# A two-layer cross-attention and mixture-of-experts kernel: the step between its layers reordered, and the last expert slot's second product spread over two banks

## The chip, the cores and the metric

One Trainium2 chip, one of its cores. The time is device microseconds from start to end of one execution, the median of several. The core has five engines with queues of their own: TensorE (PE, matrix products, with PEld for its weight loads), VectorE (DVE), ScalarE (ACT), GpSimd (POOL) and SyncE (SP, which here only issues DMAs). Each runs its instructions in the order of the program and stops at a wait for a semaphore.

## The reference, cut to what matters

There are 8 batch elements of 112 tokens by 256 channels, and for each a context of 375 rows. Two layers follow one another, each a cross-attention and then a mixture of 8 experts:

```
x = x + L0_xattn(LN(x), ctx, ctx)       # one head of 256, out @ W.T + b
x = x + L0_ffn(LN(x))                   # 8 experts, one per token (argmax), gelu, scaled by its probability
x = x + L1_xattn(LN(x), ctx)            # 16 heads of 16: q = LN(x) @ Wq.T, k, v from ctx, softmax, @ Wo.T
x = x + L1_ffn(LN(x))                   # 8 experts, two per token, relu, capacity 140 per expert
```

## The kernel before, in words

The program is one instruction list per engine, written out by hand; semaphores order them. Its stages are these.

**First attention, 0 to about 63 us.** The 8 elements run in a pipeline. Beside them the routing for the first experts goes in groups (`ROUTES`, line 50: elements 0-1, 2-3, 4-5, then 6 alone, then 7 alone). For a group DVE finds the best expert (`route_best`, 1596), marks it (`route_hot`, 1615), PE counts ranks (`gate_ranks`, 775), DVE makes a slot position (`route_weight`, 1627; `route_place`, 1634), and POOL scatters the rows to DRAM (`scatter_route`, 549). SP loads the slots of the first experts (`load_slots`, 392) when all scatters have landed.

**Values and keys for the second attention** are products of the context. The value product of an element has three parts; the first two (`values_pair`, 811) fill one PSUM bank, the third (`values_last`, 816) half of another. `JOB_BANKS` (48) names the banks, and the order of the values sets the counts that others wait for. ACT copies them out (1283 to 1295). A key is split into three bf16 pieces: the high piece by ACT (`keys_high`), the rest by DVE (`rest`, 1670), the middle by ACT (`middle`, 1327), the low by DVE (`low`, 1684). SP stores the pieces to DRAM (`store_keys`, 321), then loads them back in another layout as stacks (`load_key_stack`, 334). The queries go the same way (`store_queries`, 327; `load_query_stack`, 341, three DMAs for each element and half). The first pair of elements has its queries split in halves, called `"h"` 0 and 1 in the tables; `"q"` is another pair's.

**First experts, about 74 to 164 us.** For each slot PE turns the tokens (`slot_tokens`, 926), makes the first product (`slot_up`, 953), a key product (`slot_keys`, 979) and the second product (`slot_down`, 967: two halves of 128 output channels, both into bank 5, one count at the end). ACT adds the bias and moves both halves to `yT` (1425 to 1429), PE turns them back (`slot_results`, 987, four transposes and one count), DVE scales them (`slot_results`, 1776) and POOL scatters them (`put_results`, 541). The second layer's experts (about 328 to 396 us) use the same functions, ACT in a loop over pairs of slots.

**The layer step, about 164 to 205 us.** SP reads the experts' rows back (457: elements 0-1, then 2-7, into the tile `gone`, which lies in `w`). DVE adds them to the stream (`queries_add`, 1870), takes moments, and normalises them (`queries_norm`, 1880) with POOL's reciprocal roots (`rsqrt`, 529). PE makes the queries of two elements at a time (`queries`, 1076). The head scores of the second attention (`head_scores`, 1098) start when both stacks of element 0 are there.

**Second attention, about 189 to 307 us.** Steps `i` = 0 to 17 for each element: a head's scores ahead of time (PE), its maximum (DVE, `head_max`, 1977), the maxima split by POOL (`max_parts`, 672) and turned by PE (`maxes_turn`, 1110), then the transposed scores (1115), ACT's exponential, the product with the values. Splits of later keys and queries are hung at fixed steps (2028 to 2047), and so is SP's loading for the element two later (472 to 491).

## Time and profile before

| | us |
|---|---|
| median of the runs | 406.44 (405.38 to 408.37, 3 runs) |
| the profiled execution | 407.64 |
| its span, first to last instruction | 405.9 |

The rows further below are from that one execution. Views by line give what an engine did and for how long; the chain that ended last follows from the last instruction back to what released each piece; waits name who waited for whom; a tile's view gives all instructions on one tensor. Times of day are us from the span's start. A matmul in float32 counts as two instructions in PE's rows. In "x2" or "x4" is the number of instructions merged in a row.

### The profile page before, as it was taken

The numbers are of one execution on the slowest core, as the hardware profiler recorded it, in microseconds if no ns is written. First come the engines' busy times: TensorE is split into PE (matmuls) and PEld (weight loads), VectorE is DVE, ScalarE is ACT, GpSimd is POOL, SyncE is SP. The second block draws the span as 40 slices with busy tenths as digits, with TensorE's granted clock in tenths as the row PEclk, the third lists the DMA queues.
The fourth block names the chain that finished last, engine by engine and source line by source line (L and its number), as shares of the span: only waits on it lengthen the run. The fifth ranks groups of instructions, "written<-read, shape, count | busy, mean of one in ns | idle before, by whom it ended". The sixth has DMA issues, their size and how long they took to land.

```text
span 405.9 us, 8758 instructions
## 1 busy us (share of the span) xinstructions
PE 374.2 (92%) x3264; PEld 317.8 (78%) x3264; DVE 186.4 (46%) x608; ACT 178.4 (44%) x489; POOL 134.4 (33%) x309
## 2 busy tenths in 40 slices
PE   7999889999999999877798999999999899999990
PEld 4766666899999999754577787878877589999980
DVE  4355657632212222168985767776684411122100
ACT  1433334643343334325565556656666223444330
POOL 4634434011111111132441335544534512234422
PEclk9999999999999999999999999999999999999997
DMA  7999231656596999143399976788600128889711
GB/s 249 368 387 415 94 88 48 176 214 238 181 265 212 277 261 226 45 121 99 110 349 213 238 188 158 166 230 205 157 13 16 28 57 308 266 288 285 235 21 14
DMA packets 34398, 76.25 MB, mean 188 GB/s; under 512 B 10913, under 2 KB 22443, under 8 KB 30130
## 3 DMA queue, kind: packets, MB, share of 16 engines
q1 hardware_dynamic: 30482, 70.56, 58.4%
q0 software_dynamic: 3712, 4.73, 5.1%
q8 instruction: 27, 0.44, 0.5%
q10 hardware_dynamic: 160, 0.37, 0.3%
q14 instruction: 17, 0.14, 0.1%
HBM read 61.96 MB, written 14.93 MB: 189 GB/s over the span
## 4 chain that ended last, share of the span: by engine, by line
PE 76%; DMA 7%; DVE 6%; ACT 3%; POOL 2%; issue 2%; SPq 1%; POOLq 0%; ACTq 0%; DVEq 0%
PE bank L975 17%; PE bank L963 17%; PE bank L1108 5%; PE bank L1144 5%; PE bank L1126 4%; PE bank L1129 4%; PE bank L824 3%; PE bank L804 3%; PE bank L746 2%; PE bank L845 2%; PE bank L861 2%; PE bank L870 2%; DVE head_max L1982 2%; DMA query_stack<-query_parts 2%; DMA w<-expert_rows 2%
## 5 line engine op out<-in xcount | busy, mean ns | idle before, releaser
L963 PE MATMUL bank<-queries_rest,w 128*128 128x168 f32 (+1 forms) x512 | 72.1, 295 | 0.7 <-DVE queries_rest L1768 0.7
L1513 ACT ACTIVATE probsT<-bank 125x336 f32<-125x336 f32 x128 | 56.5, 450 | 34.2 <-PE bank L1129 32.3
L1982 DVE TENSOR_REDUCE head_max<-bank 112x1 f32<-112x375 f32 x128 | 65.9, 540 | 9.7 <-PE bank L1108 9.3
L975 PE MATMUL bank<-query_split,w 128*128 128x168 f32 (+1 forms) x512 | 70.1, 295 | 0.0
L975 PEld LDWEIGHTS bank<-query_split,w 128*128 128x128 f32 x512 | 68.3, 190 | 2.0
L963 PEld LDWEIGHTS bank<-queries_rest,w 128*128 128x128 f32 x512 | 68.5, 190 | 1.1 <-issue 1.1
L1419 ACT ACTIVATE query_split<-bank,small 128x168 f32<-128x168 f32 (+1 forms) x128 | 42.8, 386 | 32.6 <-PE bank L963 32.2
L1783 DVE TENSOR_SCALAR xpair<-bank,slot_meta 84x256 f32<-84x256 f32 (+1 forms) x32 | 13.9, 475 | 88.9 <-PE bank L993 88.9
L1108 PE MATMUL bank<-key_stack,query_stack 128*112 128x375 bf16 x128 | 42.5, 339 | 4.2 <-DVE head_max L1982 2.1
L1129 PEld LDWEIGHTS bank<-query_stack,key_stack 128*125 128x125 bf16 x384 | 42.1, 137 | 2.7
L545 POOL DMA_INDIRECT expert_rows<-xpair,slot_ids x16 | 15.1, 942 | 84.5 <-DVE xpair L1783 82.1
L1129 PE MATMUL bank<-query_stack,key_stack 128*125 128x112 bf16 x384 | 41.9, 218 | 0.0
L1126 PE MATMUL bank<-max_T,pick_max 128*125 128x336 bf16 x128 | 40.5, 316 | 0.8 <-ACT max_T L1275 0.7
L601 POOL DMA_INDIRECT out_tokens<-xpair,slot_ids x16 | 23.4, 1463 | 49.5 <-DVE xpair L1783 47.1
L1427 ACT ACTIVATE ctx<-bank,small 128x168 f32<-128x168 f32 (+1 forms) x32 | 10.7, 386 | 59.2 <-PE bank L975 59.2
L533 POOL TENSOR_SCALAR ln_var_eps<-ln_mean_var 112x1 f32<-112x1 f32 x32 | 7.6, 237 | 55.6 <-DVE ln_mean_var L1571 55.5
L1108 PEld LDWEIGHTS bank<-key_stack,query_stack 128*112 128x112 bf16 x128 | 16.2, 130 | 11.6 <-DVE head_max L1982 6.3
L1144 PE MATMUL bank<-probsT,vals 125*17 125x112 f32 x768 | 24.6, 261 | 0.7 <-ACT probsT L1513 0.4
L804 PE MATMUL bank<-weights_T,ctxT 128*125 128x256 f32 x96 | 23.2, 383 | 0.7 <-issue 0.4
L824 PE MATMUL bank<-ctxT,weights_T 128*128 128x375 f32 x64 | 23.0, 487 | 0.0
L1126 PEld LDWEIGHTS bank<-max_T,pick_max 128*125 128x125 bf16 x128 | 17.4, 136 | 5.8 <-ACT max_T L1275 2.2
L535 POOL TENSOR_TENSOR ln_rstd<-ln_var_eps,neg_half 112x1 f32<-112x1 f32 x32 | 19.2, 600 | 2.7
(229 smaller groups left out, 535.6 us busy)
## 6 DMA issues: line engine op xcount, KB each, us to landing
w<-in_L_up SPq DMA_DIRECT2D x16, 1024.0 KB, 5.3
w<-in_L_down SPq DMA_DIRECT2D x16, 1024.0 KB, 6.2
key_stack<-key_parts SPq DMA_DIRECT2D x32, 281.2 KB, 5.3
key_parts<-key_split SPq DMA_DIRECT2D x8, 562.5 KB, 9.0
ctx<-in_ctx_rows SPq DMA_DIRECT2D x8, 384.0 KB, 7.5
key_stack<-key_parts SPq DMA_DIRECT2D x16, 187.5 KB, 5.2
query_stack<-query_parts SPq DMA_DIRECT2D x32, 84.0 KB, 4.0
ctxT<-in_ctx_cols SPq DMA_DIRECT2D x1, 1500.0 KB, 16.3
```

The costliest lines, as they stand in the source:

```text
L601: pool.indirect_dma_start(out=out, out_offset=bass.IndirectOffsetOnAxis(ap=sid[u][0:HALF[1], g:g + 1], axis=0), in_=ytok[u][0:HALF[1], g, ...
L804: return mm(bank[at_bank][0:KP, (j % 2) * D:(j % 2 + 1) * D], ctxT[:, b, c, j * KP:(j + 1) * KP], wT[:, WV, c, :], start=(c == 0), stop=(c ...
L824: return mm(key_bank(b, o)[:, 0:KL], wT[:, WK, c, o * P:(o + 1) * P], ctxT[:, b, c, :], start=(c == 0), stop=(c == 1))
L963: last = mm(bank[1 + q][:, r * CAPS[k]:(r + 1) * CAPS[k]], w1[u][:, c, f * P:(f + 1) * P], xsT[k][u][:, c, :], start=(c == 0), stop=(c == 1))
L975: last = mm(bank[5][:, d * CAPS[k]:(d + 1) * CAPS[k]], w2[u][:, f, d * P:(d + 1) * P], hT[k][:, f, :], start=(f == 0), stop=(f == FC - 1))
L1108: mm(bank[score_bank(n)][0:T, 0:KL], qst[u][g][:, j, :], kst[u][:, h, :], start=True, stop=True).then_inc(S["h_s"], 1)
L1126: mm(dst.rearrange("p (k t) -> p k t", t=T), pick[:, j, :], mT[g][:].unsqueeze(1).to_broadcast([P, KT, T]), start=True, stop=False)
L1129: last = mm(dst[:, k * T:(k + 1) * T], kst[u][:, h, k * KP:(k + 1) * KP], qst[u][g][:, j, :], start=False, stop=(k == KT - 1))
L1144: last = mm(bank[at][r * HW:r * HW + VW, n * T:(n + 1) * T], vals[:, b * KT + j, h, :], probsT[h % (2 * QUAD)][:, j * T:(j + 1) * T], star ...
L1419: last = nc.scalar.activation(hT[k][:, f, :], bank[1 + q][:, r * n:(r + 1) * n], func, bias=col(64 * k + e * FC + f))
L1513: nc.scalar.activation(probsT[i % (2 * QUAD)][:], bank[4 + i % 2][0:KP, 0:KT * T], ACT.Exp, scale=1.0 / HD ** 0.5).then_inc(S["h_exp"], 1)
L1982: v.tensor_reduce(hmax[g][:, j:j + 1], bank[score_bank(b * NH + h)][0:T, 0:KL], axis=AX.X, op=ALU.max).then_inc(S["h_max"], 1)
```

## The change

Seven things change.

1. Element 6's routing is placed before element 7's expert is marked (DVE).
2. The last part of value 2 moves into the start of the first experts (bank 5), the last part of value 3 into the first head scores of the second attention (bank 7), where `maxes_turn` then waits for its copy.
3. The last slot of both expert stages gets `last_down` and `last_results`: each half of the second product has its own bank and count, ACT moves the first while PE makes the second, and the first two transposes do not wait for the second half. ACT's loop in the second stage is cut by its last two slots, which are written out.
4. In the layer step DVE takes query half 0's rest right behind the moments of elements 2 and 3, and puts their normalisations between the splits; ACT takes both high halves before both middles; PE makes half of key 7 ahead of the second pair's queries.
5. Two of the four additions of expert rows move from DVE to POOL, behind the roots of elements 0 to 3.
6. The low pieces of keys 6 and 7 move from the layer step and element 0 to element 2 (steps 7 and 16), their stores from there to element 3.
7. The second of the three DMAs of element 0's first query stack is issued by ACT.

The diff, cut to its core (the renumbered waits are left out):

```diff
-    JOB_BANKS = {..., ("v", 2): (4, 5), ("v", 3): (4, 5),
+    JOB_BANKS = {..., ("v", 2): (5, 5), ("v", 3): (4, 7),
...
# SP
             def load_query_stack(b, g):
                 for i in range(3):
+                    if b == g == 0 and i == 1:
+                        continue
...
             for g in range(DC):
                 load_query_stack(1, g)
-            store_keys(6)
             store_queries(1)
...
                     if b == 0:
-                        store_keys(7)
                         store_queries(2)
                     elif b == 1:
                         store_queries(3)
+                    elif b == 3:
+                        for m in (6, 7):
+                            store_keys(m)
...
# POOL
-            for b in range(B - 2):
+            for b in range(4):
+                rsqrt(2, b)
+            pool.wait_ge(S["x2"], 2)
+            for p in (2, 3):
+                pool.tensor_tensor(x[:, 2 * p:2 * p + 2], x[:, 2 * p:2 * p + 2], gone[:, 2 * p:2 * p + 2], ALU.add
+                                   ).then_inc(S["x2"], 1)
+            for b in range(4, B - 2):
                 rsqrt(2, b)
...
# PE
-            values(2)
+            values_pair(2)
...
+            def last_down(k):
+                n, s = CAPS[k], NE - 1
+                pe.wait_ge(F[k]["w2_in1"], 16 * (NE // 2))
+                for d in range(DC):
+                    for f in range(FC):
+                        if d == 0 and f % 2 == 0:
+                            pe.wait_ge(F[k]["h"], s * 4 + f // 2 + 1)
+                        last = mm(bank[(5, 0)[d]][:, 0:n], w2[1][:, f, d * P:(d + 1) * P], hT[k][:, f, :],
+                                  start=(f == 0), stop=(f == FC - 1))
+                    last.then_inc(F[k]["down"], 1)
+
+            def last_results(k):
...
+                for c in range(DC):
+                    pe.wait_ge(F[k]["yT"], NE + c)
+                    for g in range(2):
+                        last = tr(bank[7 - g][0:m, c * P:(c + 1) * P], yT[k][:, c, g * m:(g + 1) * m], ident[:])
+                        if c:
+                            last.then_inc(F[k]["y_ps"], 1)
...
                     slot_tokens(0, 0, 0, 0)
-                    values_last(3)
+                    pe.wait_ge(S["v_sb"], nth_value(2, 0))
+                    values_last(2)
...
             queries_turn(1)
+            keys(7, 0)
             pe.wait_ge(S["part_r"], nth_split("h", 0))
             queries(1)
-            for o in range(DC):
-                keys(7, o)
+            keys(7, 1)
...
+                if h == 7:
+                    values_last(3)
             values_last(B - 1)
...
+            pe.wait_ge(S["v_sb"], nth_value(3, 1))
             maxes_turn(0, 0)
...
# ACT
+            def load_third(b, g):
+                src = q_parts[b // 2, g, 1, b % 2].rearrange("(d h) t -> d (h t)", h=HPC)
+                act.dma_start(qst[b % 2][g][3 * HD:6 * HD].rearrange("p h t -> p (h t)"), ...)
...
+                if isinstance(s, int) and s == NE - 1:
+                    for d in range(DC):
+                        act.wait_ge(F[k]["down"], NE + d)
+                        nc.scalar.activation(yT[k][:, d, :], bank[(5, 0)[d]][:, 0:n], ACT.Identity,
+                                             bias=col(P + 16 * k + e * DC + d)).then_inc(F[k]["yT"], 1)
...
             for o in range(DC):
                 queries_half(o)
+            for o in range(DC):
                 middle("h", o)
             queries_copy(1)
             keys_high(6)
+            act.wait_ge(S["q_half"], 16)
+            load_third(0, 0)
             middle("k", 6)
...
-            values_copy(B - 1)
+            values_copy_pair(B - 1)
+            values_copy_last(3)
+            values_copy_last(B - 1)
...
# DVE, last slot
                 for g in range(2):
+                    if final:
+                        dve.wait_ge(F[k]["y_ps"], NE + g)
...
# DVE, second attention
                         if i == 5:
                             low("q", 1)
-                            low("k", 7)
-                            queries_add(3)
...
+                    if b == 2 and i in (7, 16):
+                        low("k", (6, 7)[i // 16])
```

**The order on DVE for element 6 and 7.** First before, from the index of element 7's best expert on; `pos_1` is the slot position that a scatter waits for.

```order
L1612 MAX_INDEX topx<-tops,logits 112x8
L1619 CAST topg<-topx 112x1
L1621 TENSOR_TENSOR hots<-eidx,topg 112x8
L1625 TENSOR_TENSOR hsum<-hots 112x8
L1630 COPY xpair<-tokid 112x1
L1632 RECIPROCAL xpair<-wsums 112x1
L1639 TENSOR_TENSOR rank<-hots,bank 112x8
L1642 TENSOR_REDUCE rsum<-rank 112x1
L1644 SCALAR_TENSOR_TENSOR pos_1<-topg,rsum 112x1
```

After the change:

```order
L1685 MAX_INDEX topx<-tops,logits 112x8
L1703 COPY xpair<-tokid 112x1
L1705 RECIPROCAL xpair<-wsums 112x1
L1712 TENSOR_TENSOR rank<-hots,bank 112x8
L1715 TENSOR_REDUCE rsum<-rank 112x1
L1717 SCALAR_TENSOR_TENSOR pos_1<-topg,rsum 112x1
L1692 CAST topg<-topx 112x1
L1694 TENSOR_TENSOR hots<-eidx,topg 112x8
L1698 TENSOR_TENSOR hsum<-hots 112x8
```

The five rows from `xpair<-tokid` to the first `pos_1` (element 6) stand ahead of the three rows that mark element 7's expert.

**The order on DVE in the layer step.** Before, from the addition of elements 2 to 7's rows on; `w_1` holds those rows and then the normalised tokens, the 128x224 rows are query halves, the 128x375 rows key 6.

```order
L1871 TENSOR_TENSOR x_tokens<-x_tokens,w_1 112x512
L1569 BN_STATS ln_stats<-x_tokens 112x6
L1571 BN_AGGR ln_mean_var<-ln_stats 112x2
L1569 BN_STATS ln_stats<-x_tokens 112x6
L1571 BN_AGGR ln_mean_var<-ln_stats 112x2
L1576 TENSOR_SCALAR w_1<-x_tokens,ln_mean_var,ln_rstd 112x256 x2
L1680 SCALAR_TENSOR_TENSOR queries_rest<-bank,small,query_split 128x224
L1694 TENSOR_TENSOR query_split<-queries_rest,query_split 128x224
L1680 SCALAR_TENSOR_TENSOR queries_rest<-bank,small,query_split 128x224
L1694 TENSOR_TENSOR query_split<-queries_rest,query_split 128x224
L1871 TENSOR_TENSOR x_tokens<-x_tokens,w_1 112x512
L1667 SCALAR_TENSOR_TENSOR keys_rest<-bank,small,key_split 128x375 x2
```

After the change, the same stretch:

```order
L1951 TENSOR_TENSOR x_tokens<-x_tokens,w_1 112x512
L1642 BN_STATS ln_stats<-x_tokens 112x6
L1644 BN_AGGR ln_mean_var<-ln_stats 112x2
L1642 BN_STATS ln_stats<-x_tokens 112x6
L1644 BN_AGGR ln_mean_var<-ln_stats 112x2
L1753 SCALAR_TENSOR_TENSOR queries_rest<-bank,small,query_split 128x224
L1649 TENSOR_SCALAR w_1<-x_tokens,ln_mean_var,ln_rstd 112x256
L1767 TENSOR_TENSOR query_split<-queries_rest,query_split 128x224
L1649 TENSOR_SCALAR w_1<-x_tokens,ln_mean_var,ln_rstd 112x256
L1753 SCALAR_TENSOR_TENSOR queries_rest<-bank,small,query_split 128x224
L1767 TENSOR_TENSOR query_split<-queries_rest,query_split 128x224
L1642 BN_STATS ln_stats<-x_tokens 112x6
```

Half 0's rest now stands ahead of both normalisations and its low piece between them; an addition is gone; the rest of key 6 comes behind the next moments, and its low piece is gone from here.

**The order on SP around the key stores.** Before, from the last DMA of the query stacks of element 1 on; 128x6x375 is a key's store, `w` are the second layer's first weights, 128x6x112 a query store.

```order
L346 DMA query_stack<-query_parts 32x1x896
L324 DMA key_parts<-key_split 128x6x375
L331 DMA query_parts<-query_split 128x6x112 x2
L309 DMA w_0<-in_L_up 128x2048
L312 DMA w_0<-in_L_down 128x2048
L309 DMA w_1<-in_L_up 128x2048
L338 DMA key_stack<-key_parts 48x1x3000 x2
L338 DMA key_stack<-key_parts 32x1x3000
L346 DMA query_stack<-query_parts 48x1x896 x2
L346 DMA query_stack<-query_parts 32x1x896
L324 DMA key_parts<-key_split 128x6x375
L331 DMA query_parts<-query_split 128x6x112 x2
```

After the change:

```order
L359 DMA query_stack<-query_parts 32x1x896
L342 DMA query_parts<-query_split 128x6x112 x2
L320 DMA w_0<-in_L_up 128x2048
L323 DMA w_0<-in_L_down 128x2048
L320 DMA w_1<-in_L_up 128x2048
L349 DMA key_stack<-key_parts 48x1x3000 x2
L349 DMA key_stack<-key_parts 32x1x3000
L359 DMA query_stack<-query_parts 48x1x896 x2
L359 DMA query_stack<-query_parts 32x1x896
L342 DMA query_parts<-query_split 128x6x112 x2
```

Both key stores are gone from this stretch; they stand some 30 rows later.

## Rows read from the trace of the kernel before

**Rows 1.** Busy time of a stretch: us, each engine's busy time (instructions), PEclk, DMA share, GB/s

```profile
249.44:263.84 14.40, 14.31 (x198) 11.62 (x197) 10.53 (x31) 8.98 (x24) 6.48 (x25) 1.00 0.70 158
```

**Rows 2.** DVE in order of time, routing of elements 6 and 7: start, us, instruction

```profile
64.95 0.16 DVE L1612 FIND_INDEX8 topx<-tops,logits 112x8 uint32<-112x8 f32 x1
...
65.61 0.15 DVE L1630 COPY xpair<-tokid 112x1 f32<-112x1 f32 x1
...
66.12 0.16 DVE L1644 SCALAR_TENSOR_TENSOR pos<-topg,rsum 112x1 int32<-112x1 f32 x1
```

**Rows 3.** POOL in order of time, the last two scatters of the first routing

```profile
66.56 0.94 POOL L553 DMA_INDIRECT slot_tokens<-xpair,pos  x1 [1.69 <-DVE pos L1644]
67.81 0.95 POOL L553 DMA_INDIRECT slot_tokens<-xpair,pos  x1 [0.30 <-issue]
```

**Rows 4.** The chain that ended last, start of the first experts: start, us, what

```profile
73.95 0.90 PE bank L804 x4
74.85 4.66 PE bank L963 x32
```

**Rows 5.** Instructions on the tile xtok, 60 to 82 us: min/median/max ns, first and last start

```profile
L931 PEld LDWEIGHTS bank<-ident,xtok x8: 137/141/143, 73.3 to 79.5; 84*128 84x128 f32 x8
```

**Rows 6.** The chain, end of the first experts

```profile
163.45 0.70 ACT ctx L1427 x2
...
164.19 0.65 PE bank L993 x4
...
164.87 0.49 DVE xpair L1783
```

**Rows 7.** DVE in order of time, the last moments of elements 2 and 3

```profile
179.44 0.18 DVE L1571 BATCH_NORM_AGGREGATE ln_mean_var<-ln_stats 112x2 f32<-112x6 f32 x1
```

**Rows 8.** The chain, layer step

```profile
180.34 0.60 POOL ln_rstd L535
...
181.38 0.37 DVE queries_rest L1680
...
182.62 2.32 DMA query_parts<-query_split
...
185.55 1.29 SPq L346
...
186.88 2.19 DMA query_stack<-query_parts
...
189.21 0.34 PE bank L1108
```

**Rows 9.** The chain, element 0 of the second attention

```profile
194.21 0.88 PE bank L804 x4
...
200.39 1.38 POOL max_parts L680
...
202.61 0.21 POOL max_parts L683
...
202.86 0.22 PE bank L1113
```

**Rows 10.** DVE in order of time, key 7's low piece and the last addition

```profile
200.78 0.93 DVE L1688 TENSOR_TENSOR key_split<-keys_rest,key_split 128x750 bf16<-128x750 f32 x1
201.63 0.68 DVE L1871 TENSOR_TENSOR x_tokens<-x_tokens,w 112x512 f32<-112x512 f32 x1
```

**Rows 11.** PE's waits, 219.4 to 233.8 us: total, times, longest

```profile
PE bank L1108 <- DMA query_stack<-query_parts: 0.7, 1, 0.7
```

**Rows 12.** The chain, last slot of the second experts

```profile
396.23 0.48 DVE xpair L1783
```

**Rows 13.** ACT's DMA issues at the program's start, in order of time

```profile
1.39 0.58 ACTq L1281 DMA_DIRECT2D len_i<-in__lenS  x1
```

**Rows 14.** Line 700, POOL's addition of a bias to four elements: min/median/max ns

```profile
L700 POOL TENSOR_TENSOR x_tokens<-x_tokens,small x2: 1997/1998/1998, 194.8 to 206.5; 112x1024 f32<-112x1024 f32 x2
```

**Rows 15.** DMA issues landing in 205 to 232 us: KB each, median us to landing

```profile
key_parts<-key_split SPq DMA_DIRECT2D x1, 562.5 KB, 12.0
```

More of the change, by code:

```diff
@@ L245, in build_program, with nth_value, nth_low, downs @@
                  for t, r, n in zip(tok_rows, (STRIDE, CAPS[1]), CAPS)]
+        def nth_value(b, part):
+            return V_STEPS.index((b, part)) + 1
+        LOWS = [one for one in SPLITS if one not in (("k", 6), ("k", 7))] + [("k", 6), ("k", 7)]
+        def nth_low(kind, b):
+            return LOWS.index((kind, b)) + 1
+        def downs(s):
+            return s + 1 if not isinstance(s, int) or s < NE - 1 else s + 2
         def nth_split(kind, b):
@@ L1408, in _ @@
             keys_high(1)
[L1409 removed]
+            values_copy_pair(2)
             middle("k", 1)
@@ L1547, in _ @@
             second_row(LAST, 1)
-            for s, u, it in pairs(act):
+            with act.Fori(0, NE // 2 - 1) as it:
+                for u in range(2):
+                    slot(1, it * 2 + u, it * 2 + u)
+            for s in (NE - 2, NE - 1):
                 slot(1, s, s)
@@ L1891, in _ @@
             queries_moments(1)
-            queries_norm(1)
-            for o in range(DC):
-                rest("h", o)
-                low("h", o)
-            queries_add(2)
+            rest("h", 0)
+            normalise(2, 2, gone[:, 2])
+            low("h", 0)
+            normalise(2, 3, gone[:, 3])
+            rest("h", 1)
+            low("h", 1)
+            queries_moments(2)
             rest("k", 6)
-            queries_moments(2)
-            low("k", 6)
             queries_norm(2)
```

90 lines of the change are left out of this document (52 added, 38 removed).

## The prediction

> **What bounds the kernel now.** I read the busy time by stretches first, then the chain that ended last in order of time, then the engines in order of time where the chain leaves PE. In the steady part of the second attention an element takes 14.40 us and PE is busy for 14.31 of it [rows 1]; nothing in the change touches that. PE has slack only at five seams, and there the change works: the start of the first experts [rows 2 to 5], their end [rows 6], the layer step [rows 7, 8], element 0 and the stack loads of the second attention [rows 9 to 11], and the last slot [rows 12]. At each the reader is to see that the chain runs through DVE, ACT, POOL or a DMA, so that a step taken out there moves the end.
>
> **Part 1, start of the first experts.** The rows of element 6 wait for a position that DVE writes at 66.12, although the five steps that make it take only 66.12 - 65.61 = 0.51 and could follow the index at 64.95 directly [rows 2]. Behind that index (some 0.08 for the issue) they would write it at 65.54, 0.58 sooner. POOL issues the two scatters 67.81 - 66.56 = 1.25 apart [rows 3], so the second could start at 67.2; but element 7's marks now come 0.5 later (five steps stand ahead of them), its position about 0.3 later, and its scatter would start near 67.3, a gain of 0.5. SP's load then lands 0.5 sooner: it had landed by 73.3, when PE loads the first piece of it as weights [rows 5], so by 72.8 now. PE itself does four instructions less ahead of the slot (0.90 for such a four [rows 4]) and waits up to 0.5 more for element 7's marks. The turns end 0.3 after 72.8, then come the 0.90 that fill the wait for DVE's copy; the first product starts near 74.0 instead of 74.85. Gain 0.85; 0.4 if only PE's own 0.90 less 0.5 comes through, 1.0 at most.
>
> **Part 2, end of the first experts.** ACT's two moves take 0.70, the four turns 0.65, then DVE starts [rows 6]. With a bank for each half the first move and two turns lie beside PE's second half, or right behind it. What stays is one move (half of 0.70, 0.35) and the first of two turns (about 0.25, where DVE waited for all four). That is 0.35 + 0.40 = 0.75 less; I take 0.70, and 0.35 if the turns cost as before.
>
> **Part 3, the layer step.** Before, half 0's rest starts at 181.38, behind two normalisations which wait for POOL's roots (the second ends at 180.94), and its store is issued at 182.62, 1.24 later [rows 8]. Now it starts when the moments end, 179.44 + 0.10 [rows 7], so the store is issued about 179.54 + 1.24 + 0.07 = 180.85 and lands 2.32 later at 183.2 instead of 184.94. From there to the scores the old chain takes 189.21 - 184.94 = 4.27: three issues on SP, the second of 1.29, and 2.19 for the flight of the last [rows 8]. With the middle one on ACT, SP has two: 0.6 and a flight of 2.2 make 2.8, 3.5 if the second again takes 1.29. ACT is free for its one after the high pieces of key 6, near 184, so it lands with the others.
>
> Against this stands POOL's new work. Two additions of 112x512 follow the root that ends at 180.94. A bias to 112x1024 takes POOL 2.00 [rows 14], so I take 1.0 for each: they run from 180.9 to 183. In that time DVE has the second normalisation and half 1's low piece to do, and SP stores half 1 before it loads anything of half 0. That POOL and DVE can hold each other up is in the trace: POOL's first step on the maxima takes 1.38 and ends at 201.77, just when DVE's low piece of key 7 ends (200.78 + 0.93 = 201.71), while a later step of that chain takes 0.21 [rows 9, 10]. If DVE waits for POOL in the same way, half 1's low piece ends near 183.4 (the second addition's end and 0.4 for itself) instead of 182.6 (181.38 + 1.24, its rest coming right behind the second normalisation), and SP's first load is issued at 184.0 instead of 183.2. Without that wait the scores start at 183.2 + 2.8 to 3.5 = 186.0 to 186.7; with it at 186.8 to 187.5. I take 187.1, a gain of 2.1, since the one meeting of the two that rows show cost the full wait. Ends: 3.0 without the wait, 1.0 with it and three DMAs as slow as before.
>
> The Trainium skill (SBUF — State Buffer, "Who interferes with whom") speaks against this edit in the same sense: the pair of ports is an exclusive lock, a DVE instruction with two SBUF inputs contends with a GpSimd instruction that reads SBUF, and issue order decides who blocks. By that rule POOL's addition, issued first, blocks half 1's low piece; the trace agrees for the other direction (the 1.38), and shows no row for this one. The sum by the rule is the one above with the wait, without it 0.7 less.
>
> The Trainium skill (DMA: Bandwidth & Descriptors, "Issuing engines are not separate DMA queues") says that starting DMAs on several engines saves only the sequencer's time for starting them. By it ACT's piece is worth the 1.29 of SP's second issue and no more, which is inside the bounds; no run here shows a stack piece on ACT yet.
>
> The issue costs ACT some 0.6 (0.58 at the start [rows 13]); behind it stand the middle of key 6, the high halves of pair 1 and key 7's high pieces, which the scores need only some 4 us later. A wait there, for half 0's store, is over by then. PE fills its old wait for the turned queries with half of key 7, and so ends its work before 187.
>
> **Part 4, value 3 in the head scores.** Four instructions (0.88 for such a four [rows 9]) come between heads 7 and 8, where DVE has a query rest to do and PE waits anyway; but the turn of the maxima now also waits for a copy. Cost between 0 and 0.88; I take 0.3.
>
> **Part 5, element 0.** Key 7's low piece (0.93) and an addition (0.68) leave DVE while POOL splits the maxima that PE waits for [rows 10]. The split runs from 200.39 to 202.82, PE turns at 202.86 [rows 9]. Its four steps at about 0.2 with gaps, begun when half a piece of query work is over, end at about 201.6. Gain 1.2; 0.3 if the exponentials or DVE's next maxima are late instead, 1.3 at most. In element 2 the two low pieces lie beside PE's full 14.40, with DVE at 10.53 before [rows 1].
>
> **Part 6, the stack loads.** PE waits 0.7 for a query stack in element 1 [rows 11]. A key store of 562.5 KB, 12.0 to land there [rows 15], leaves the queue ahead of it. But part 5 brings PE 1.2 nearer to the load, so I count 0.4 of the 0.7; ends are +0.9 with a second wait gone, and -0.6.
>
> **Part 7, the last slot.** As part 2, up to the scaling at 396.23 [rows 12]: gain 0.70, or 0.35. The two slots that ACT's loop loses are written out behind it, with the same instructions: nothing.
>
> **Sum.** 0.85 + 0.70 + 2.1 - 0.3 + 1.2 + 0.4 + 0.70 = 5.65. The profiled execution took 407.64, 1.7 more than its span, and would take 402.0. It lies 1.2 above the median of the runs; on that median, 406.44, the forecast is 400.8. All good ends give 1.0 + 0.75 + 3.0 + 0 + 1.3 + 0.9 + 0.75 = 7.7 and 398.7; all bad ones 0.4 + 0.35 + 1.0 - 0.88 + 0.3 - 0.6 + 0.35 = 0.9 and 405.5.
>
> **The rivals.**
> - *POOL and SP eat the layer step.* The additions hold DVE, half 1 is late, the three pieces take 4.1 as before: part 3 is 1.0, part 5 0.9. For it: the 1.38 [rows 9]. Against: two of three issues are on one queue only. 5.65 - 1.1 - 0.3 = 4.25, 402.2; with part 4 at its worst 402.8. I write 402.6.
> - *The stack loads become the bound.* The second layer's weights are issued behind pair 1's query store, which moves with parts 1 to 3 but not with part 5. For it: PE already waits for a stack there [rows 11]. Then part 5 and part 6 give nothing: 5.65 - 1.6 = 4.05, 402.4, and 403 with a wait of 0.6 more.
> - *The edits are hidden.* Each seam has a second wait close behind the first; the bad ends, 405.5.
> - *Slower: the late key stores.* In element 3 two stores stand in SP's queue ahead of element 5's second half. At 12.0 each [rows 15] they take 24, and a stack has one element's time, 14.40, before PE wants it: 24 - 14.4 = 9.6 late, 410.4. It decides as soon as the two take over 14.4 together. Against it: the DMA engines are at 0.70 there [rows 1], not full as where the 12.0 was read.
>
> **How the numbers follow.** The forecast has 0.60, with 399.3 to 402.2 as its own range; the first rival 0.18, the second 0.12, the third 0.06, the slower one 0.04. A measurement of this kernel tells about 1% from no change, 4.1 us, so faster means below 402.4. The forecast gives nearly all of its 0.60 to faster, the first two rivals under half of their 0.30, together 0.72; the rest and the third rival make 0.24 for no change, the last 0.04 for slower. The range is 398.8 to 404.6: it leaves out the slower rival, most of the third and a little at the fast end.
>
> **What would show it.** In the changed kernel: the first product of the experts near 74.0; DVE's scaling 0.7 sooner behind the last second product at both ends; the first query store about 1.3 behind the moments, the scores 7.6 behind them (9.7 before); POOL's split of element 0's second maxima near 1.2 instead of 2.4; no wait for a stack in elements 1, 5 and 6. Low pieces or normalisations of more than 0.8 beside POOL's additions would show the first rival. The forecast is wrong if the scores start less than 1.5 sooner against the moments, or if PE waits for stacks longer than before.

## The result and the profile after

The changed kernel takes 404.83 us in the median of 20 runs (402.74 to 407.55). The kernel before takes 407.0 in 20 runs beside them (405.38 to 408.37). The ratio is 0.995 with a 95% interval of 0.9934 to 0.9966: faster by half a per cent, less than the 1% that the prediction called the least that tells from no change. The forecast was 400.8, with a range from 398.8 to 404.6. The change is worth about 2.2 instead of 5.65.

The profiled execution took 403.65, its span 401.8. Its chain that ended last (start, us, what), at the places of [rows 4, 6, 8, 9 and 12] and at two places that had no row before:

```profile
73.95 4.66 PE bank L983 x32
...
163.34 0.49 DVE xpair L1863
...
179.38 3.62 DMA query_parts<-query_split
183.02 0.55 SPq L359
183.61 2.43 DMA query_stack<-query_parts
...
197.54 0.53 POOL max_parts L694
...
198.57 0.21 POOL max_parts L697
...
233.32 0.85 DVE key_split L1761
...
241.06 0.85 DVE key_split L1761
...
392.12 0.48 DVE xpair L1863
```

The first product of the experts starts 0.90 sooner (74.85 in [rows 4]), the scaling at their end 1.53 sooner (164.87 in [rows 6]), the scaling of the last slot 4.11 sooner (396.23 in [rows 12]). GpSimd's split of the maxima runs from 197.54 to 198.78, 1.24 instead of 2.43 in [rows 9]. The two rows of `key_split` are new: key 6's and key 7's low pieces now stand on the chain.

The layer step in order of time (DVE, POOL and PE, start, us, instruction):

```profile
178.09 0.42 DVE L1753 SCALAR_TENSOR_TENSOR queries_rest<-bank,small,query_split 128x224 f32<-128x224 f32 x1
...
179.45 2.54 POOL L703 TENSOR_TENSOR x_tokens<-x_tokens,w 112x512 f32<-112x512 f32 x2
179.52 1.35 DVE L1649 TENSOR_SCALAR w<-x_tokens,ln_mean_var,ln_rstd 112x256 f32<-112x256 f32 x1 [0.16 <-POOL ln_rstd L549]
...
181.69 0.56 DVE L1767 TENSOR_TENSOR query_split<-queries_rest,query_split 128x224 bf16<-128x224 f32 x1 [0.46 <-ACT query_split L1328]
...
186.17 0.34 PE L1158 MATMUL bank<-key_stack,query_stack 128*112 128x375 bf16 x1 [0.78 <-DMA query_stack<-query_parts]
```

The first rest starts as soon as the moments end, and the store is issued 1.29 behind it, as forecast. Then two things differ: the store takes 3.62 to land (2.32 in [rows 8]), and the second normalisation takes 1.35 while GpSimd adds. The scores start 186.17 - 178.09 = 8.08 behind the moments, which end at 178.09; they started 9.67 behind them before, and 7.6 was forecast.

Elements 2 and 3 of the second attention, busy time of a stretch, and TensorE's waits in the first of them (total, times, longest):

```profile
230.23:245.83 15.60, 14.46 (x197) 11.71 (x197) 12.10 (x33) 9.01 (x24) 7.89 (x21) 1.00 0.64 157
245.83:260.23 14.40, 14.31 (x197) 11.63 (x197) 10.53 (x31) 8.97 (x24) 7.13 (x29) 1.00 0.88 198
```

```profile
PE bank L766 <- DVE xpair L1649: 0.9, 1, 0.9
```

Element 2 takes 1.20 longer than its neighbour, and DVE is busy for 12.10 instead of 10.53. The low piece at 233.3 stands ahead of the normalisation that the choice's turn needs, so TensorE waits 0.9 for it; the one at 241.1 stands ahead of head maxima.

### The profile page after: what moved, and what is told of

It is laid out like the page before. It is cut to its first block, busy times and chain, and to the rows that moved or that the text cites. A ratio compares the mean times of both kernels' runs of the same rounds, so it can differ in the third digit from the quotient of the medians.

```text
span 401.8 us, 8728 instructions
## 1 busy us (share of the span) xinstructions
PE 373.6 (93%) x3264; PEld 317.5 (79%) x3264; DVE 186.0 (46%) x606; ACT 178.5 (44%) x489; POOL 136.9 (34%) x311
## 4 chain that ended last, share of the span: by engine, by line
PE 74%; DMA 8%; DVE 8%; issue 2%; ACT 2%; POOL 2%; SPq 1%; POOLq 0%; DVEq 0%
PE bank L983 17%; PE bank L995 15%; PE bank L1158 4%; PE bank L1194 4%; PE bank L1176 4%; PE bank L1179 4%; PE bank L844 3%; PE bank L824 3%; DMA query_stack<-query_parts 3%; DVE head_max L2062 3%; PE bank L881 3%; PE bank L865 2%; PE bank L766 2%; PE bank L890 2%; PE bank L1025 2%
## 5 line engine op out<-in xcount | busy, mean ns | idle before, releaser
L995 PE MATMUL bank<-query_split,w 128*128 128x168 f32 (+1 forms) x448 | 61.4, 295 | 0.0
L995 PEld LDWEIGHTS bank<-query_split,w 128*128 128x128 f32 x448 | 59.8, 190 | 1.8
L1492 ACT ACTIVATE ctx<-bank,small 128x168 f32<-128x168 f32 (+1 forms) x28 | 9.4, 385 | 52.0 <-PE bank L995 52.0
```

Source lines behind the costliest of these rows:

```text
L995: last = mm(bank[5][:, d * CAPS[k]:(d + 1) * CAPS[k]], w2[u][:, f, d * P:(d + 1) * P], hT[k][:, f, :], start=(f == 0), stop=(f == FC - 1))
```

## The experiments

All ratios are to the kernel before, run beside each. The names are those of the runs. The changed kernel has 0.9934 to 0.9966; where a variant's interval overlaps that one, the difference of the medians is no proof, and the stages in the traces have to show it.

### The same two kernels again, and three more executions of the changed one

*before_again*, no edit.

> The kernel before, unchanged, for the granted clock of its runs. Theory (run to run variation): the two profiles differ by 4.0 us and the medians by 2.2 because the profiled run of the changed kernel was one at full clock and most of its other runs were not; then the runs of the kernel before show a clock near 0.993 in nearly all cases and lie within 1.5 us of 407.0. Rival: both kernels lose the clock equally often, runs of the kernel before spread from 0.978 to 0.994 too, and the gap has another cause.

407.33 in 12 runs, ratio 0.9996 (0.9979 to 1.0012); the mean clock of its runs was 0.985 to 0.992. The rival holds: both kernels lose the clock.

*after_again*, no edit.

> The changed kernel, unchanged, for a second profile. Theory (clock): runs with a granted clock of 0.983 or less are 2 to 3 us longer than those at 0.993. Theory (instruction fetch): TensorE fetches 16 KB of its program at 180.36, while the first query store is under way, and the one of 16 engines that carries it finishes the store 1.3 late; TensorE executes the same instructions each time, so the fetch falls into the store again, the store takes 3.6 (2.3 before), and the scores start 8.1 behind the moments. Rival: the late engine was chance, the store takes 2.3 and the scores start 7.7 behind the moments.

404.82 in 12 runs, ratio 0.9953 (0.993 to 0.9976). Its two runs with a clock of 0.983 and 0.984 took 407.45 and 407.28, those at 0.991 and above 404.1 to 405.6. That is what the first theory expected, but four runs at 0.986 and 0.987 took 403.6 to 404.4, so the mean clock alone does not order the runs. Against the second theory the store took 2.32: TensorE ran at half clock from 176 on, so the store was issued 1.6 later, at 180.99, and the fetch at 180.6 was ahead of it. The scores started at 186.42 all the same.

*after_look1, after_look2, after_look3*, no edit, one execution each.

> The changed kernel, unchanged, for one more profile of one execution. Theory (the gain in the middle hangs on chance in each execution): where the clock falls to half in the layer step, or the gather of half the stream lands late, or a stack lands late in element 1, the end of element 1 lies at 231 to 232.5 instead of 230.2, and the stages from element 3 on are as long as in the first profile. Rival: the stages up to element 1 repeat within 0.4 and what differs comes later.

> As the look before it: the end of element 1 between 230.2 and 232.5, with the elements from the third on at 14.4 each and the second at 15.6; rival: they repeat within 0.4 and the later stages differ.

> As the two looks before it: the end of element 1 between 230.2 and 232.5, with the elements from the third on at 14.4 each and the second at 15.6; rival: they repeat within 0.4 and the later stages differ.

They took 405.87, 406.28 and 403.73. So five executions of the changed kernel (mean 404.64) can be laid beside two of the kernel before. In the table each stage runs from one start to the next in TensorE's and VectorE's rows; elements are counted from one output product (L1162 before, L1212 after) to the next.

| stage | forecast | before | after, five executions | mean change |
|---|---|---|---|---|
| to the experts' first product | -0.85 | 74.71, 74.63 | 73.81, 73.72, 73.83, 74.30, 73.83 | -0.77 |
| to the scaling of the last slot | -0.70 | 90.16, 90.15 | 89.53 to 89.54 | -0.63 |
| layer step and element 0 | -3.0 | 53.48, 53.73 | 50.98, 51.30, 52.32, 51.38, 50.90 | -2.23 |
| element 1 | -0.4 | 16.62, 16.31 | 15.84, 15.84, 16.06, 16.23, 16.06 | -0.46 |
| element 2 | 0 | 14.40, 14.40 | 15.60 to 15.61 | +1.20 |
| element 5 | 0 | 14.41, 14.41 | 14.40, 14.40, 15.18, 15.69, 14.85 | +0.49 |
| second experts to the last scaling | -0.70 | 67.96, 67.95 | 67.24 to 67.25 | -0.71 |

The sum is -3.11, and the last scaling is 3.07 sooner on the mean. The theory was right for the stages up to element 1 (their end lies between 230.2 and 231.8), but it left one out: element 5 differs too, by up to 1.29.

The third row holds two things. From the scaling to the scores takes 24.34 and 23.59 before, 22.83, 23.16, 24.20, 23.24 and 22.76 after: 0.7 less on the mean, where part 3 forecast 2.1. Element 0 from there takes 29.14 and 30.14 before and 28.1 in all five: 1.5 less, where parts 4 and 5 forecast 0.9. TensorE's wait for a stack near 228, in element 1 of the kernel before (0.7 and 0.4), is gone in all five; four of them have a new one between 215.6 and 217.6 (0.2 to 1.0).

### Where the low pieces of keys 6 and 7 stand

*low_spread*:

```diff
-                    if b == 2 and i in (7, 16):
-                        low("k", (6, 7)[i // 16])
+                    if b in (2, 3) and i == 4:
+                        low("k", b + 4)
```

> The changed kernel with key 6's low piece at step 4 of element 2 and key 7's at step 4 of element 3, where VectorE waits 2.1 for TensorE. Theory (place of the low pieces): element 2 takes 14.40 instead of 15.60, elements 3 and 4 stay at 14.40, and the time falls by 1.2, to 403.6 on the median of 404.83. Rival (VectorE or its lock with GpSimd, wherever the pieces stand): elements 2 and 3 take 14.9 each, no gain. Second rival (stack loads): element 2 is shorter, but the stack of a later element is then awaited 0.5 to 1.0.

403.47, ratio 0.9929 (0.9901 to 0.9957), 1.35 below the changed kernel in the median, with intervals that overlap. Its elements 2 and 5, and TensorE's waits in element 5:

```profile
230.19:244.60 14.41, 14.32 (x201) 11.62 (x197) 11.39 (x32) 8.98 (x24) 6.80 (x24) 1.00 0.69 166
...
273.40:288.59 15.19, 14.36 (x200) 11.49 (x197) 10.65 (x31) 8.98 (x24) 6.58 (x26) 1.00 0.78 185
```

```profile
PE bank L1158 <- DMA query_stack<-query_parts: 0.7, 1, 0.7
```

The same instruction at a step where VectorE waits for TensorE costs nothing: the 1.2 was its place. Element 2 takes 15.59 to 15.61 in all ten executions, of six kernels, that have the pieces at steps 7 and 16, and 14.39 to 14.41 in all six that have them here. In element 5 a stack is awaited, as in three of the five executions above; after_look2 has the longest:

```profile
PE bank L1158 <- DMA query_stack<-query_parts: 1.2, 1, 1.2
```

*low_store* adds:

```diff
-                    elif b == 3:
-                        for m in (6, 7):
-                            store_keys(m)
+                    elif b in (2, 3):
+                        store_keys(b + 4)
```

> low_spread with key 6's store one element sooner (behind the first half of the stacks that SP loads in element 2) and key 7's where both were, in element 3. Theory (two stores in a row make a stack late): with low_spread TensorE waits 0.7 for a query stack near 275, which gives back part of the 1.2; with one store per element no stack is awaited there, and the time is 0.7 below low_spread's 403.5, 402.8. Rival: the wait near 275 comes from the 1 MB of weights that SP issues at 261, the store's place does not matter, and the time stays at 403.5.

403.39 in 6 runs, ratio 0.9902 (0.9881 to 0.9922). No stack is awaited from element 2 on and element 5 takes 14.40. The median falls by less than the 0.7 expected, the ratio by 0.0027 (1.1), with intervals that overlap. Over all kernels, element 5 is 0.45 to 1.81 longer in 5 of 11 executions with two stores in a row and in none of 5 with one per element: the two stores make that stack late, in part of the executions.

### The layer step

*adds_on_dve* puts GpSimd's two additions back on VectorE:

```diff
-            for p in (2, 3):
-                pool.tensor_tensor(x[:, 2 * p:2 * p + 2], ...
+            queries_add(2)
             queries_moments(2)
...
                             low("q", 1)
+                            queries_add(3)
```

> The changed kernel with the two additions of its part 5 back on VectorE (0.68 each, one behind half 1's low piece, one in element 0), everything else kept. Theory (the lock of the two engines is not on the path here): the second normalisation takes 0.41 instead of 1.35 and half 1's store is issued 0.7 to 1.0 sooner, but the stacks wait for the first store's last engine, so the scores start within 0.2 of the changed kernel's 8.1 behind the moments; in element 0 the split of the second maxima is 0.3 to 0.7 later; in all 0.3 to 0.7 slower. Rival (the lock costs the layer step what the forecast missed): the scores start 0.6 to 1.0 sooner behind the moments, in all 0.3 faster or the same.

403.62 in 6 runs, ratio 0.991 (0.9885 to 0.9935), where 0.3 to 0.7 slower was expected. The second normalisation, in order of time:

```profile
179.49 0.41 DVE L1645 TENSOR_SCALAR w<-x_tokens,ln_mean_var,ln_rstd 112x256 f32<-112x256 f32 x1
```

In its profile (full clock) the scores start 8.29 behind the moments, as the theory has it: the first store's last engine decides, and landed 3.36 behind its issue. The gain in the median must come from other executions. In after_look1, where the clock falls, VectorE's rows are these:

```profile
178.73 1.38 DVE L1649 TENSOR_SCALAR w<-x_tokens,ln_mean_var,ln_rstd 112x256 f32<-112x256 f32 x1
180.13 1.35 DVE L1767 TENSOR_TENSOR query_split<-queries_rest,query_split 128x224 bf16<-128x224 f32 x1
```

The low piece of half 0, which the first store waits for, meets an addition here. It takes 0.91 to 1.35 in all six executions that have GpSimd's additions and a fall of the clock, 0.38 or 0.39 in the five that have the additions at full clock, and 0.39 in the three that have the fall with the additions on VectorE. So the additions delay the first store where the clock falls; what that is worth in the time is not shown.

*sp_third* puts the middle piece of the first query stack back on SP:

```diff
-                    if b == g == 0 and i == 1:
-                        continue
...
-            act.wait_ge(S["q_half"], 16)
-            load_third(0, 0)
```

> The changed kernel with the middle piece of the first query stack back on SP. Theory (ScalarE's issue is worth SP's one): SP issues three at 0.6 each, the scores start 0.6 later behind the moments, 8.7, and the time grows by 0.6. Rival (the flight is bound by the DMA engines, not by the issues): the pieces land as before, the scores start 8.1 behind. Second rival (the second issue takes 1.3 as in the kernel before): 9.4 behind.

405.68, ratio 0.9965 (0.9945 to 0.9985); the scores start 186.99 - 178.45 = 8.54 behind the moments. Against the first profile the piece on ScalarE is worth 0.46, against after_look3, also at full clock, 0.27; one issue on SP takes 0.59 here, and the 1.29 of [rows 8] did not come again. The longer time (0.85 in the median) is not clear of noise. The Trainium skill (DMA: Bandwidth & Descriptors, "Issuing engines are not separate DMA queues") allows that much, the time of the issue; the trace agrees, within the 0.59.

*pe_shift* puts 32 waits on TensorE, 16 instructions once paired, ahead of the first queries:

```diff
+            for _ in range(32):
+                pe.wait_ge(S["bo_sb"], 1)
             queries_turn(0)
```

> The changed kernel with 16 more semaphore instructions on TensorE (waits for what is long done) ahead of the turn of the first queries, where it waits for VectorE anyway: they move its program, and with it the fetch, some 2 us ahead of the query store. Theory (fetch): the fetch stands near 178, the store lands 2.3 behind its issue, SP and ScalarE issue their first stack pieces as soon as half 1's store is out, 0.4 sooner, and the scores start 7.7 behind the moments: 0.4 less in all. Rival (the late engine has another cause, the store's short packets or the lock): the store takes 3.6 as before and the scores start 8.1 behind.

404.93, ratio 0.995 (0.9931 to 0.9969), no gain in time, but it tells about the fetch. The DMA view of the changed kernel from 180 to 181 has this row (queue, kind: packets, MB, share of 16 engines):

```profile
q8 instruction: 1, 0.02, 5.5%
```

In pe_shift that packet of 16 KB stands between 176 and 177:

```profile
q8 instruction: 1, 0.02, 7.5%
```

The store of half 0 and ScalarE's issue that waits for it, in order of time, in pe_shift:

```profile
180.48 2.85 SPq L342 DMA_DIRECT2D query_parts<-query_split  x2
...
182.82 0.66 ACTq L1355 DMA_DIRECT2D query_stack<-query_parts  x1
```

Half 0's store is in within 182.82 - 180.48 = 2.34. The next packet now falls into pair 1's store, which takes 3.56; but that store takes 2.8 to 4.7 in the other executions too, beside other transfers, so it shows nothing. The scores started at 186.46, since TensorE's own work, at half clock in this execution too, stands on the chain there.

*after_clock* fills TensorE's waits ahead of and behind the first queries' turn:

```diff
+            keep_clock(5)
             queries_turn(0)
+            keep_clock(3)
             queries(0)
```

> The changed kernel with eight products on TensorE that nobody reads (112x448, 0.2 each), five while it waits 1.2 for VectorE ahead of the turn of the first queries and three while it waits 0.7 for ScalarE behind it. In all executions seen, TensorE is busy for 1.7 of the 4 us from 172 to 176; then in some the granted clock falls to 0.50 for 3.4 or 6.8 us. Theory (the fall follows the half idle stretch, and TensorE's own work is then what the scores wait for): the clock stays at 1.00 from 172 to 187, the scores start 22.5 to 23.0 behind VectorE's scaling of the last slot in each execution (22.8 to 24.2 in the changed kernel), and the median falls by 0.4 to 0.8, to 404.2. Rival (the fall has nothing to do with it): the clock still falls in some executions, no gain; the fillers cost 0.1 to 0.3.

404.47 in 6 runs, ratio 0.9931 (0.9904 to 0.9958), 0.35 below the changed kernel, which is not clear of noise. The 1.7 of the expectation is too narrow: TensorE is busy for 1.5 to 2.8 of those 4 us. Busy time by stretches, first of after_look1, then of after_clock (length, then TensorE's busy time first; PEclk is third from the end):

```profile
174.00:176.00 2.00, 0.81 (x5) 0.42 (x5) 0.87 (x2) 0.60 (x2) 0.37 (x1) 0.82 1.08 294
176.00:178.00 2.00, 2.00 (x5) 1.83 (x6) 1.34 (x5) 0.12 (x1) 0.92 (x3) 0.50 0.17 39
...
180.00:182.00 2.00, 2.00 (x4) 1.10 (x4) 1.98 (x4) 0.10 (x1) 1.23 (x1) 0.50 0.04 8
```

```profile
174.00:176.00 2.00, 1.54 (x10) 0.87 (x9) 1.16 (x3) 0.34 (x1) 1.09 (x3) 1.00 1.05 309
176.00:178.00 2.00, 1.87 (x10) 1.41 (x9) 0.84 (x2) 0.76 (x3) 0.00 (x0) 1.00 0.57 160
...
180.00:182.00 2.00, 1.52 (x8) 0.88 (x7) 1.84 (x3) 0.00 (x0) 2.00 (x3) 1.00 0.38 80
```

In after_look1 the granted clock goes to 0.50, the lower of its two levels (1.2 GHz), and the chain there runs through TensorE's own work:

```profile
175.98 3.35 PE bank L1130 x8
179.34 3.96 PE bank L844 x8
...
186.47 1.26 PE bank L844 x4
```

Eight query products take 3.35; in the first profile they took 1.78. With the fillers all 6 runs had a mean clock of 0.991 to 0.994, and the scores started 186.78 - 164.20 = 22.58 behind the scaling, inside what the theory expected. The trace has no fall in the layer step, and 0.991 to 0.994 is what executions without one have (0.990 to 0.994; those with one 0.983 to 0.990). So filling the half idle stretch goes with a clock that stays up; a gain in time is not shown. The profiled execution, 406.62, is the longest of its six: TensorE waits 1.7 and 1.8 for stacks in elements 1 and 5, and the experts' first product starts at 74.66.

### The ends alone, and the weights' loads

*ends_only* undoes parts 3, 5 and 6 (VectorE's, GpSimd's and SP's order in the layer step and element 0 as before, the third piece on SP).

> The changed kernel with parts 3, 5 and 6 undone (layer step, VectorE's and GpSimd's work, keys 6 and 7, stack loads as before), so that parts 1, 2, 4 and 7 alone stand against the kernel before. Forecast for these: 0.85 + 0.70 - 0.3 + 0.70 = 1.95. Theory (the ends gave what was forecast, the middle lost the rest): 1.7 to 2.0 less than before, ratio 0.9955; the middle parts then bring some 0.2 in the median where 3.7 was forecast. Rival (the loss is spread, the ends too give less in most runs than in the profile): 0.9 to 1.3 less, ratio 0.997.

405.88, ratio 0.9971 (0.995 to 0.9992), as the rival has it, though the interval holds the theory's 0.9955 too. In its profile the scalings gain what they should (163.37 and 394.04, 2.1 below the mean of the two profiles before). Element 1 takes 17.32 (16.62 and 16.31 before), with waits of 0.7 and 1.3 for stacks, and the stretch up to it is shorter by about as much. Why the median gains 0.8 less than this profile is not shown.

*late_weights* issues the second layer's first weights, 4 MB, near 290 instead of at 199 to 201 and 262.

> The changed kernel with the 4 MB of the second layer's first weights issued behind the stream of element 5 (near 290) instead of at 199 to 201 and at 262. Theory (contention): these 3 MB stand ahead of the stacks of element 2 and later while the DMA engines are full (share 1.04 from 200 to 216); without them no stack is awaited in elements 0 to 2 (0.8 and 0.2 in the changed kernel), and the spread of the runs, 402.7 to 407.5, narrows: 1.0 less in the profile, 1 to 2 less in the median, 403.3. Rival (the DMA engines are not what the slower runs wait for): 0.8 at most goes in the profile, the median falls by less than 0.5. Second rival: the weights are late for the second experts or hold up their tokens, slower by 1 or more.

405.98, ratio 0.9969 (0.9948 to 0.999), slower than the changed kernel by 1.15 in the median, with intervals that overlap. In its profile TensorE waits for no stack and the second experts are not late; but that one execution, 403.89, was the shortest of its 12. What the others wait for no trace shows; it stays open.

### Put together

*spread_dve* is low_store with the additions on VectorE.

> low_store (low pieces in elements 2 and 3, one key store per element) with the two additions back on VectorE as in adds_on_dve. Theory (GpSimd's additions cost the layer step in the runs where TensorE's clock falls to half in it, and are a loss of their own): the two gains add, 2.0 and 1.6 against the changed kernel's 404.8, and the time is 401.2, ratio 0.986. Rival (adds_on_dve's gain came from few runs; the additions are not on the path in most): the time stays at low_store's 403.4, or 0.3 above it by the addition in element 0.

402.83, ratio 0.9886 (0.9854 to 0.9919): the gains do not add; on top of low_store the additions give 0.6, which is not clear of noise. In element 1 TensorE now waits longer for a stack (0.2 in the first profile of the changed kernel):

```profile
PE bank L1153 <- DMA query_stack<-query_parts: 1.3, 1, 1.3
```

*spread_dve_shift* adds 16 instructions on TensorE at two places.

> spread_dve with 16 more semaphore instructions on TensorE ahead of the first queries, and 16 more between heads 7 and 8 of element 0's scores, so that neither fetch of TensorE's program falls into a query store (the first at 176 to 178, the second ahead of 198). Theory (a fetch in a store makes its last engine late): half 0's store lands 2.3 behind its issue in each case, the scores start 7.0 to 7.4 behind the moments in runs at full clock, and the time is 0.5 to 0.9 below spread_dve. Rival (TensorE's own work, or SP's second store, ends as late): no more than 0.3 below spread_dve.

403.82, ratio 0.9923 (0.9898 to 0.9949), 1.0 slower than spread_dve. The second group, between heads 7 and 8, held TensorE for 1.3 that nothing hid, so this run does not tell what the fetch costs in time. It moved the fetch as pe_shift did, to 176.7, and half 0's store landed in 2.31.

*spread_weights* is spread_dve with the 4 MB of weights one by one:

```diff
+                if b == 2:
+                    sp.wait_ge(S["layer0_done"], 1)
+                    load_first(1, 0, 0)
...
+                if b == 4:
+                    load_first(1, 1, 1)
```

> spread_dve with the 4 MB of the second layer's first weights issued one per element, behind the streams of elements 2 to 5, instead of 3 MB at 199 to 201 and 1 MB near 260. Theory (the stack loads of elements 1 and 2 are what the ends' gain and the layer step's run into, because 3 MB stand ahead of them): no stack is awaited in element 1 (1.3 in spread_dve), the element takes 15.3 to 15.9 instead of 16.6, and the time is 0.7 to 1.3 below spread_dve's 402.8. Rival (the wait only moves, to a stack of elements 3 to 6 or to the second experts): element 1 is shorter and a later stage gives it back, within 0.4 of spread_dve or slower.

402.48, ratio 0.9878 (0.9847 to 0.9908). No stack is awaited and element 1 takes 15.85 (16.62 in spread_dve), but 0.35 in the median is within the rival's bound and within the noise. In the three executions whose 4 MB of weights come late or one by one (late_weights, spread_weights, spread_clock) TensorE waits for no stack at all between 200 and 305; in the other 16 it does in all but after_again.

*spread_clock* adds the eight fillers.

> spread_weights with the same eight products. Theory: the clock stays at 1.00 in the layer step, the scores start 22.0 to 22.5 behind the scaling (22.8 in spread_weights), and the time is 0.3 to 0.7 below spread_weights' 402.5. Rival: no gain, or 0.2 slower by the fillers.

401.60 in 5 runs (401.08 to 403.12), ratio 0.986 (0.9834 to 0.9886): the shortest of all, 5.9 below the kernel before (407.48 beside it). The 0.9 below spread_weights is not clear of noise. The clock of its runs was 0.990 to 0.994. Its profile does not bear out the price of the layer step: the scores start 186.90 - 163.89 = 23.0 behind the scaling, because the half that comes first landed late in this execution (the addition at 173.49, 171.2 in after_look1): TensorE's own work, at full clock, then ends at 186.74 and the scores follow it.

## Why the prediction was wrong, step by step

- **Two steps failed**, one in part 3 and one in part 5. Part 3 gave 0.7 on the mean instead of 2.1, and the low pieces of part 5 cost 1.20 in element 2 where nothing was counted.
- **Part 3.** One step that failed is "PE fills its old wait for the turned queries with half of key 7, and so ends its work before 187", which is 185.5 here, since the experts end 1.5 sooner. It holds at full clock, where that work ends at 185.2 and 185.4. Where the clock falls to 0.50 it ends at 186.2 to 187.4, and the scores start behind it at 186.4 to 187.6; in one of the three the stack lands last, 0.2 later, because the store too left late. In after_look1 that makes the layer step 1.4 longer than in the first profile. The term that was mis-sized is the store's landing, "2.32 later": 3.62 and 3.83 in the two executions at full clock, in which a fetch fell into it. Part 3 gave 1.5 and 1.6 there, against the first profile before. By its own sign, scores less than 1.5 sooner against the moments, the forecast stood in the first profile (1.59) and failed in the other four executions (1.40 in after_look3, less in the rest).
- **Parts 4 and 5 in element 0** gave 1.5 where 0.9 was forecast. The split was right, 1.19 in the first profile. The rest lies in the base: one of the two executions before took 1.0 longer there.
- **Part 1** was right: 0.85 forecast, 0.77 on the mean; in one of five executions the tokens came later and the gain was 0.37. All 17 executions with part 1 in them start the first product at 73.72 to 74.66, 0.57 sooner on the mean, so the 0.77 has some luck in it.
- **Part 2** and **part 7** were right and repeat: 0.63 and 0.71, with 0.70 forecast for each.
- **The first rival**'s mechanism is there. GpSimd's first addition blocks a whole instruction of VectorE, 1.35 instead of 0.41, though at full clock it met the normalisation and not, as forecast, half 1's low piece (0.56); where the clock falls it blocks half 0's low piece, 0.91 to 1.35. The two additions took 2.54, forecast 2.0. By the prediction's own sign, more than 0.8 beside the additions, this rival shows in every execution that has them. The Trainium skill (SBUF — State Buffer, "Who interferes with whom") says that whoever issues first holds the shared ports for its whole instruction; the 1.35 agrees. Taking the additions away is worth 1.2 in the median of the changed kernel, and 0.6 on top of low_store, where it is not clear of noise.
- **Part 5, second half, failed outright**, a term put at nothing: "In element 2 the two low pieces lie beside PE's full 14.40, with DVE at 10.53 before". It cost 1.20 in every execution. A free 3.87 of VectorE in an element says nothing of where it is free: the pieces stood ahead of results that TensorE takes within 1 us. Against the same work in element 0 before, the change moved it from one path to another.
- **Part 6** was right on the mean (0.46, forecast 0.4), and in its mechanism: the wait near 228 is gone, and ends_only, without part 6, has one of 1.3 at 226.6. The sign "no wait for a stack in elements 1, 5 and 6" failed: four of the five executions wait at the start of element 1. So the second rival holds in part: in ends_only and spread_dve the stacks of element 1 take back some of what comes sooner.
- **The slower rival** was right in its place and wrong in its size: element 5 is 0.45 to 1.29 longer in three of five executions, not 9.6. In the five the stack behind the two stores was late by 1.2 at most, an eighth of that, and by 1.8 in after_clock; the 12.0 of [rows 15] was read where the DMA engines were full (share 1.02 from 205 to 232, 0.70 in [rows 1]).
- **The sum**: 5.65 less 1.2, 0.5 and 0.8 is 3.15; the stages give 3.1 and the medians 2.2. The two profiled executions before, 407.64 and 407.34, lie above their median of 407.0, which explains a part of that gap; the rest stays open. The base was off too: 406.44 was a median of three runs, and later ones gave 407.0 to 407.5, so 0.6 to 1.0 of the distance from 400.8 to 404.83 belongs to the base and not to the change.

## What to carry to other kernels

An engine's free time in a stretch is no cover; look up what stands behind the moved instruction on its engine and how soon another engine takes that, and put it where the engine waits for something that is surely late. Work out a seam from more than one execution, and with TensorE at either clock where it has been half idle just before, since a gain that only moves the end from a DMA to TensorE's own work disappears there. When a step comes sooner, look at which transfers it meets: here the stack loads took back part of two gains until the weights ahead of them were spread.

## What was not expected of the hardware

- TensorE's program comes in packets of 16 KB over the same 16 engines that carry the data: more instructions on TensorE alone moved such a packet out of the first query store (pe_shift, spread_dve_shift), and the delay was gone. That store of 168 KB took 3.36 to 3.83 to land in the five executions in which the packet started 0.3 to 1.0 behind the store's issue, 2.32 to 2.69 in the six in which it started 0.2 to 0.9 ahead of it, and 2.31 to 2.33 in the other eight. In the first profile of the changed kernel 15 of its 16 landings are in by 181.7 and the last at 183.0.
- The granted clock falls to 0.50 in the layer step in 10 of the 17 profiled executions without fillers, of both kernels; TensorE has been busy for 1.5 to 2.6 of the 4 us from 172 to 176 there, and for 1.6 to 2.8 in the other 7, so its busy time alone does not tell them apart. With eight products that nobody reads it did not fall there in the profiled executions of two kernels, and the mean clock of all their 11 runs, 0.990 to 0.994, is that of executions without a fall. In all 19 profiled executions it falls once more in the last 10 us or so, so the mean clock of a run tells the two apart only roughly.
- Executions of the same program differ by 0.6 at the experts' start, by 1.4 in the layer step and by 1.3 in element 5; the first profile of the changed kernel lies 1.2 below its median.
